# Layer 2's output projection as three rounded products, four heads at a time, on a software-pipelined cross-attention kernel

### What does this kernel compute?

```python
qh = _split_heads(jnp.einsum('bnq,qi->bni', x, Wq))
kh = _split_heads(jnp.einsum('bmc,ci->bmi', context, Wk))
vh = _split_heads(jnp.einsum('bmc,ci->bmi', context, Wv))
sim = jnp.einsum('hid,hjd->hij', qh, kh) * SCALE
mean = jnp.mean(sim, axis=-1, keepdims=True)
sim = (sim - mean) * ATTN_MATRIX_SCALE + mean
attn = jax.nn.softmax(sim, axis=-1)
out = jnp.einsum('hij,hjd->hid', attn, vh)
out = out.reshape(HEADS, b, n, DIM_HEAD).transpose(1, 2, 0, 3)
out = out.reshape(b, n, HEADS * DIM_HEAD)
return jnp.einsum('bni,iq->bnq', out, Wout) + bout
...
x = _layernorm(x + _L0_xattn_ref(x, ctx_768, ...), axis=-1)
```

### Which lines change?

The output projection uses the same three rounded products as the rest. `Wout` is split into high and low halves in the preparation of keys and values. ScalarE takes a head's high half out of `psO` (`out_high`, in its order behind the next unit's third exponential), and VectorE then subtracts it from `psO` for the low half, where it used to copy. The projection is done in two parts of four heads per tile: the first part's sum is added to `y`, the second part's to that. So there are twice as many output tiles of half the heads; two of them follow each other in TensorE's order in each of two steps out of four. `outT` holds 5 heads (two halves each) in place of 12.

```diff
         Wqf = s.sb("Wqf", [P, CT, INNER])
+        Wof = s.sb("Wof", [P, H2, C])
         total, bias = s.sb("total", [KP2, KT2]), s.sb("bias", [KP2, KT2])
...
         total_done, bias_done, ctxS_done = s.sem("total_done"), s.sem("bias_done"), s.sem("ctxS_done")
-        kv_ps, kv_hi, kv_lo, q_hi = s.sem("kv_ps"), s.sem("kv_hi"), s.sem("kv_lo"), s.sem("q_hi")
+        kv_ps, kv_hi, kv_lo, q_hi, Wo_hi = s.sem("kv_ps"), s.sem("kv_hi"), s.sem("kv_lo"), s.sem("q_hi"), s.sem("Wo_hi")
         pieces = [(j, min(P, J - j * P), n) for j in range(JT) for n in range(INNER // 512)]
...
                 sp.dma_start(Wqf[:, :, :], io["Wq2"].rearrange("(k p) d -> p k d", p=P)).then_inc(q_in, 16)
+                sp.dma_start(Wof[:, :, :], io["Wout"].rearrange("(h p) e -> p h e", p=P)).then_inc(Wout_in, 16)
                 sp.dma_start(w["xs"][:, :, :], x_prev[0:T, :].rearrange("(n p) c -> p n c", p=P)).then_inc(w_in, 16)
...
                 sp.dma_start(w["bout"][:, :], io["bout"].partition_broadcast(P)).then_inc(w_in, 16)
-                sp.wait_ge(kv_ps, items)
-                sp.dma_start(Wout[:, :, :], io["Wout"].rearrange("(h p) e -> p h e", p=P)).then_inc(Wout_in, 16)
                 sp.wait_ge(w_in, 48)
-                sp.wait_ge(Wout_in, 16)
...
                         nc.scalar.activation(Wq[0][:, :, :], Wqf[:, :, :], ACT.Copy).then_inc(q_hi, 1)
+                    if i == len(pieces) + H2:
+                        act.wait_ge(Wout_in, 16)
+                        nc.scalar.activation(Wout[0][:, :, :], Wof[:, :, :], ACT.Copy).then_inc(Wo_hi, 1)
                     act.wait_ge(kv_ps, i + 1)
...
                         nc.vector.tensor_tensor(Wq[1][:, :, :], Wqf[:, :, :], Wq[0][:, :, :].bitcast(F32), ALU.subtract)
+                    if i == len(pieces) + H2:
+                        dve.wait_ge(Wo_hi, 1)
+                        nc.vector.tensor_tensor(Wout[1][:, :, :], Wof[:, :, :], Wout[0][:, :, :].bitcast(F32), ALU.subtract)
                     dve.wait_ge(kv_hi, i + 1)
...
 RING, PT_RING = 3, 4
-OUT_RING = 12
+OUT_RING = 5
+PARTS = 2
+HP = H2 // PARTS
 ALL_CHUNKS = B * CHUNKS
 UNITS = ALL_CHUNKS * H2
-YSTEPS = range(2, 2 + TPC)
+YSTEPS = {2: (0, 1), 3: (2, 3)}
 XSTEPS = range(3, 3 + CT)
...
-                if what == "s" and part == 1 and u >= H2 and u % H2 in YSTEPS:
-                    order.append(("y", u // H2 - 1, u % H2 - YSTEPS.start))
-    return order + [("y", ALL_CHUNKS - 1, t) for t in range(TPC)]
+                if what == "s" and part == 1 and u >= HP:
+                    order += [("y", u // HP - 1, t) for t in YSTEPS.get(u % HP, ())]
+    return order + [("y", UNITS // HP - 1, t) for t in range(TPC)]
...
                  V=[keep.sb(f"V{i}", [P, JT, INNER], F32R) for i in range(2)],
-                 Wout=early["Wout"], prob=early["prob"], bout=keep.sb("bout", [P, C]), ident=keep.sb("ident", [P, P]),
+                 Wout=[keep.sb(f"Wout{i}", [P, H2, C], F32R) for i in range(2)], bout=keep.sb("bout", [P, C]), ident=keep.sb("ident", [P, P]),
                  nhalf=keep.sb("nhalf", [P, 1]), xs=keep.sb("xs", [P, NT, C]))
...
         with Scope(nc, "attn2") as s:
-            xn = s.sb("xn", [P, NT, C])
+            xn = early["Wout"]
             xT = [s.sb(f"xT{i}", [P, CT, T], F32R) for i in range(2)]
...
             pT = [s.sb(f"pT{i}", [P, PT_RING, CHUNK], F32R) for i in range(2)]
-            outT = s.sb("outT", [P, OUT_RING, CHUNK])
+            outT = [s.sb(f"outT{i}", [P, OUT_RING, CHUNK], F32R) for i in range(2)]
             y = xn
-            NS = CHUNKS * H2 * TPC
+            NS = 4 * TPC
             nmax = s.sb("nmax", [P, NS])
...
             y_ps = s.sem("y_ps")
-            pv_ps, o_done = s.sem("pv_ps"), s.sem("o_done")
+            pv_ps, o_hi, o_done, norm0_done = s.sem("pv_ps"), s.sem("o_hi"), s.sem("o_done"), s.sem("norm0_done")
             y_done, st_done, veps_done, rstd_done, ln_done = (
...
-                    def project_out(c, t):
-                        bank = take("y", c, t)
-                        pe.wait_ge(o_done, (c + 1) * H2)
-                        for h in range(H2):
-                            last = nc.tensor.matmul(bank[:, 0:C], outT[:, (c * H2 + h) % OUT_RING, t * P:(t + 1) * P], Wout[:, h, :],
-                                                    start=(h == 0), stop=(h == H2 - 1))
+                    def project_out(part, t):
+                        bank = take("y", part, t)
+                        pe.wait_ge(o_done, (part + 1) * HP)
+                        for u in range(part * HP, (part + 1) * HP):
+                            last = mm3(nc, bank[:, 0:C], [z[:, u % OUT_RING, t * P:(t + 1) * P] for z in outT],
+                                       [z[:, u % H2, :] for z in Wout], u % HP == 0, u % HP == HP - 1)
                         last.then_inc(y_ps, 1)
...
+                    def out_high(u):
+                        if not 0 <= u < UNITS:
+                            return
+                        act.wait_ge(pv_ps, block(u + 1, 0))
+                        if u >= OUT_RING:
+                            act.wait_ge(y_ps, TPC * ((u - OUT_RING) // HP + 1))
+                        nc.scalar.activation(outT[0][:, u % OUT_RING, :], psO[:, :], ACT.Copy).then_inc(o_hi, 1)
+
                     def q_high(u):
...
                         x_high(0, k)
-                    for s_ in range(-1, UNITS + 2):
+                    for s_ in range(-1, UNITS + 3):
                         exps(s_ - 1, 2)
+                        out_high(s_ - 3)
                         p_high(s_ - 2, 1)
...
-                        if H2 <= u < UNITS and u % H2 in YSTEPS:
-                            residual(u // H2 - 1, u % H2 - YSTEPS.start)
-                        if H2 <= u < UNITS and u % H2 == YSTEPS.stop:
+                        if HP <= u < UNITS:
+                            for t in YSTEPS.get(u % HP, ()):
+                                residual(u // HP - 1, t)
+                        if H2 <= u < UNITS and u % H2 == HP + 1:
                             layer_norm(u // H2 - 1)
...
                             return
-                        dve.wait_ge(pv_ps, block(u + 1, 0))
-                        if u >= OUT_RING:
-                            dve.wait_ge(y_ps, TPC * ((u - OUT_RING) // H2 + 1))
-                        nc.vector.tensor_copy(outT[:, u % OUT_RING, :], psO[:, :]).then_inc(o_done, 1)
-
-                    def residual(c, t):
+                        dve.wait_ge(o_hi, u + 1)
+                        nc.vector.tensor_tensor(outT[1][:, u % OUT_RING, :], psO[:, :], outT[0][:, u % OUT_RING, :].bitcast(F32),
+                                                ALU.subtract).then_inc(o_done, 1)
+
+                    def residual(part, t):
+                        c = part // PARTS
                         n = c * TPC + t
                         i = n % NT
-                        dve.wait_ge(y_ps, n + 1)
+                        dve.wait_ge(y_ps, part * TPC + t + 1)
                         dve.wait_ge(xb_done, TPC * (c + 1))
-                        nc.vector.tensor_tensor(y[:, i, :], ring[at["y", c, t] % RING][:, 0:C], xn[:, i, :], ALU.add).then_inc(y_done, 1)
-                        dve.wait_ge(y_done, n + 1)
+                        if part % PARTS > 0:
+                            dve.wait_ge(y_done, (part - 1) * TPC + t + 1)
+                        nc.vector.tensor_tensor(y[:, i, :], ring[at["y", part, t] % RING][:, 0:C], xn[:, i, :], ALU.add).then_inc(y_done, 1)
+                        if part % PARTS < PARTS - 1:
+                            return
+                        dve.wait_ge(y_done, part * TPC + t + 1)
                         nc.vector.bn_stats(stats[:, i, :], y[:, i, :]).then_inc(st_done, 1)
...
                         invert_sum(s_, 1)
+                        head_out(s_ - 2)
                         p_low(s_ - 1, 1)
...
                         invert_sum(s_, 3)
-                        head_out(s_ - 2)
                         p_low(s_ - 1, 2)
...
                     for t in range(TPC):
-                        residual(ALL_CHUNKS - 1, t)
+                        residual(UNITS // HP - 1, t)
                     layer_norm(ALL_CHUNKS - 1)
```

### What does the profiler show before the change?

How to read it: one execution, slowest core, us unless ns; L and a number is a source line. 1 busy time by engine, 2 the same in 40 slices (tenths; PEclk the granted TensorE clock), 3 DMA queues, 4 the chain that set the end, 5 groups by cost and what they waited for, 6 DMA issues and landing times. The chain is left out here.

```text
span 2242.8 us, 36335 instructions
## 1 busy us (share of the span) xinstructions
PE 1965.5 (88%) x13220; PEld 1473.5 (66%) x13220; DVE 1420.7 (63%) x3096; ACT 1173.5 (52%) x2121; POOL 349.2 (16%) x450
## 2 busy tenths in 40 slices
PE   8899978999999999999935888888888889739996
PEld 6788847888888888888824444444444444327775
DVE  1477645767777676777724566666766767327786
ACT  0344436868777686877701355555655555422331
POOL 0222100000000000000020112031030020114554
PEclk9899989999999999999966799989989989869998
DMA  4301010000000000000023212221221312040110
GB/s 145 93 14 67 34 62 27 11 1 20 11 11 19 1 20 1 11 10 1 11 80 60 48 30 39 48 67 28 45 39 31 53 30 49 6 133 29 57 39 28
DMA packets 69214, 84.60 MB, mean 38 GB/s; under 512 B 15064, under 2 KB 60208, under 8 KB 68784
## 3 DMA queue, kind: packets, MB, share of 16 engines
q1 hardware_dynamic: 67904, 81.56, 14.8%
q10 hardware_dynamic: 1136, 0.73, 0.1%
HBM read 40.04 MB, written 16.78 MB: 25 GB/s over the span
## 5 line engine op out<-in xcount | busy, mean ns | idle before, releaser
L1792 DVE TENSOR_REDUCE soft_mx<-soft_bank 128x1 f32<-128x512 f32 (+3 forms) x640 | 377.6, 632 | 137.1 <-PE soft_bank L1538 95.0
L1688 ACT ACTIVATE soft_pT<-soft_psS 128x1024 f32<-128x1024 f32 (+3 forms) x384 | 292.5, 811 | 170.7 <-PE soft_psS L1569 133.1
L1042 DVE TENSOR_TENSOR attn_pT<-attn_ring,attn_pT 128x512 fp32r<-128x512 f32 (+1 forms) x320 | 218.7, 684 | 134.0 <-ACT attn_pT L972 133.9
L972 ACT ACTIVATE attn_pT<-attn_ring 128x512 fp32r<-128x512 f32 (+1 forms) x320 | 194.2, 607 | 135.7 <-PE attn_ring L920 68.8
L1020 DVE TENSOR_REDUCE attn_nmax<-attn_psS 128x1 f32<-128x616 f32 x256 | 203.7, 796 | 53.3 <-PE attn_psS L83 51.7
L1528 PE MATMUL soft_bank<-keep_ks,soft_qs 48*128 48x512 f32 (+3 forms) x768 | 161.7, 441 | 80.7 <-DVE soft_mx L1792 59.4
L962 ACT ACTIVATE soon_prob<-soon_prob,attn_rinv 128x616 f32<-128x616 f32 x256 | 203.6, 831 | 0.0
L953 ACT ACTIVATE soon_prob<-attn_psS,attn_nmax 128x616 f32<-128x616 f32 x256 | 200.3, 787 | 3.9 <-DVE attn_nmax L1020 3.4
L1528 PEld LDWEIGHTS soft_bank<-keep_ks,soft_qs 48*128 48x128 f32 x768 | 75.7, 198 | 186.7 <-DVE soft_mx L1792 128.3
L920 PE MATMUL attn_ring<-keep_ident,soon_prob 128*128 128x128 f32 (+1 forms) x1280 | 191.2, 272 | 1.0 <-DVE attn_pT L1042 0.6
L1583 PE MATMUL soft_psO<-soft_pT,keep_V 128*32 128x512 f32 (+3 forms) x1536 | 177.7, 536 | 0.0
(11 more groups left out here) (297 smaller groups left out, 4236.5 us busy)
## 6 DMA issues: line engine op xcount, KB each, us to landing
soft_qs<-soft_qk SPq DMA_DIRECT2D x192, 64.0 KB, 2.3
keep_ks<-soft_qk SPq DMA_DIRECT2D x192, 64.0 KB, 2.4
x_layer<-attn_xn SPq DMA_DIRECT2D x12, 512.0 KB, 2.9
keep_xs<-x_layer SPq DMA_DIRECT2D x5, 1024.0 KB, 5.8
fold_x_all<-in_x SPq DMA_DIRECT2D x4, 1024.0 KB, 14.3
keep_xT<-in_xT SPq DMA_DIRECT2D x4, 1024.0 KB, 6.6
x_attended<-keep_xs SPq DMA_DIRECT2D x8, 512.0 KB, 3.3
keep_x<-x_attended SPq DMA_DIRECT2D x4, 1024.0 KB, 5.6
```

Source lines behind the costliest of these rows:

```text
L972: nc.scalar.activation(pT[0][0:rows, g % PT_RING, :], ring[at["p", u, j] % RING][0:rows, :], ACT.Copy).then_inc(p_hi, 1)
L1042: nc.vector.tensor_tensor(pT[1][0:rows, g % PT_RING, :], ring[at["p", u, j] % RING][0:rows, :], pT[0][0:rows, g % PT_RING, :].bitcast(F32) ...
L1688: nc.scalar.activation(pT[:, (2 * u + z) % 4, :, 0:wd], psS[z][:, :, 0:wd], ACT.Exp, scale=SCALE3).then_inc(exp_done, 1)
L1792: nc.vector.tensor_reduce(heads, bank[at[name] % RING3][:, 0:len(zs) * wd].rearrange("p (z w) -> p z w", w=wd), X, ALU.max).then_inc(dve_r ...
```

### How long did it take before?

| | before |
|---|---|
| median of 3 runs | 2246.32 us (2243.88 to 2250.24) |
| the profiled execution's own time | 2244.58 us |
| its span in the profile | 2242.8 us |
| TensorE busy over the span | 1965.5 us (88%) |
| VectorE busy | 1420.7 us (63%) |
| ScalarE busy | 1173.5 us (52%) |
| granted TensorE clock, mean | 0.931 of full speed |
| output projection (L936) | busy 115.3 us, 512 instructions |

### What did the forecast say?

The prediction took TensorE to bound layer 2, so savings and new waits count in full: 2246 - 30 + 58 + 102 = 2376 us, lowered to 2365 because waits may partly absorb each other, in a range of 2318 to 2405.

### Faster or slower?

Change in run time: +7.0%.

The changed kernel takes 2404.03 us (median of 4 runs, 2395.74 to 2413.69), the one before 2248.28 us beside it: a ratio of 1.0697 (95% interval 1.0652 to 1.0742), 7% slower.

What follows compares the result with a forecast made beforehand.

Steps and rivals of the forecast that it cites:

- The other way that it named: Layer 2: waits fall into slack ScalarE wins elsewhere, only the saving is left, 2218 us; faster by over 0.3% given 0.08.
- The wait in every unit: Before the fifth transposes, which want the second block's ring bank: a wait of 0.9 us, in 64 units 58 us.
- The waits around two tiles: Where two output tiles stand together: waits before the second tile and the query projection, 3.4 us in 30 units, 102 us.
- the second tile's wait: Second of two output tiles waits for the bank of the fourth block: 1.9 us in each of 30 units.
- The saving: Output projection on TensorE: 256 head tiles of rounded products save about 25 us, fewer switches perhaps 5 more.
- fewer switches between kinds of product: TensorE in layer 2 changes less often between the kinds of product, saving perhaps 5 us.
- The discount: Whole kernel: some waits may partly absorb each other, so the summed 2376 us was lowered to 2365.
- The raw sum: Whole kernel: 2246 less 30 saved, plus 58 and 102 of waits, 2376 us.

### Why was the prediction right, and where it was short?

The forecast was slower, at 2365 us in a range of 2318 to 2405. The kernel takes 2404.03 us in place of 2248.28. The direction and the mechanism held, but the sum was too low, and that the median lies 1 us inside the range was luck: two of its four runs, 2405.77 and 2413.69 us, lie outside. The other way that it named, that the waits fall into slack, TensorE stays busy and only the saving is left (put at 2218 us; its own terms, 2246 - 30, give 2216), did not come: between 1000 and 1100 us TensorE is busy 83.34 of 100 us, where it was 100.00.

**The main cause.** TensorE, which was busy for 100 of 100 us in the middle of layer 2, now waits there for banks of its ring of three PSUM banks, because instructions of ScalarE and VectorE that free them stand behind others that wait. Three waits of this kind recur, 138.6 us in the records of TensorE's waits (47.7 and 90.9), where there were 0.6. Reordering the instructions of the three engines at those three places, with no work taken away, brings 2404.03 down to 2254.39 us, a ratio of 1.0010 to the kernel before (0.9996 to 1.0024). The granted clock had no part in it: from 400 us to the end of layer 2 it was 1.00 in both kernels. Only in the layer's first stretch, up to 400 us, was it lower, 0.97 before and 0.93 after; there the first two units took 1.9 us more in all, whatever the cause.

**The wait in every unit: right, and to the size.** The forecast was 0.9 us before the fifth transposes in 64 units, since the head is taken out of PSUM between the value product and the reading of the second block. Units without output tiles went from 10.48 to 11.40 us, 0.92 more. The profile states the idle time as 0.72 us, since the product before it is drawn to its modelled end; start to start is what counts (915.22 to 916.24 us, where rounded products of this size start 0.14 apart). With the head taken out later, ScalarE's read behind the next exponential and VectorE's behind two more reciprocals, and nothing else changed, the unit is back at 10.48 us and the kernel takes 2332.21.

**The waits around two tiles: right, a little low.** The forecast was 1.9 us before the second tile and 1.5 before the query projection, 3.4 in 30 units. Units with two tiles take 6.45 us more than ordinary ones, of which 24 rounded products 0.117 us apart are 2.82, so that 3.6 are waits (109 us in place of the 102 forecast). When VectorE wrote the low half of the fourth block one row maximum earlier, and nothing else changed, the unit fell from 17.85 to 15.97 us and the kernel to 2344.88: 1.88 us for the second tile's wait, as forecast. What is left, 1.7 us before the query projection, was forecast at 1.5. With the two tiles moved behind the first value product, the unit took 15.42 us and the kernel 2333.80.

**The saving: a term of the sum mis-sized.** It was put at 30 us, 25 for the cheaper products and 5 for fewer switches between kinds of product. The trace gives 20. A tile of eight heads cost TensorE 3.45 us before (13.93 less 10.48, the switch included), not the 3.61 that the merged row draws, whose end runs past the next instruction's start; two tiles of four heads cost 2.82. That is 0.63 a tile, in 32 tiles 20 us. For the 5 us of switches the trace has no room: the 16 records of a plain float32 tile start 0.216 us apart, which makes 3.45 us, all that the tile cost.

**The discount: wrong.** The raw sum was 2376, and it was cut to 2365 because waits might absorb one another. They did not: in the changed kernel each has its forecast size or more. The timelines suggest why, though no run isolates it: in front of two of the three waits ScalarE stands still until the end of one of TensorE's own value products (1.61 us before it takes a head out, 2.56 before it reads the fifth block), so when TensorE is late ScalarE is late by as much and gains nothing on it. Six units besides, those in which both the next tokens' transposes and two tiles fall, take 19.3 us, 1 us more than 17.85 and the 0.44 of those transposes; the records show a wait for the query halves there, 4.3 us in six of them. This was not foreseen.

**What the rounded products are worth here.** With all three reorderings the kernel, at 2254.39 us, is level with the one before and not 20 us faster. The second output tile no longer waits, so the query projection behind it is reached earlier and waits for its bank again, 0.65 us in each of 30 units (13.95 - 10.48 - 2.82), 20 us in all.

**Together** in layer 2: 59 + 109 + 6 - 20 = +154, measured +156.5. Ahead of layer 2 the kernel gained 8.5 us, which the forecast left out: the output weights are now loaded at the start of the preparation and not at its end, and an idle stretch of TensorE before its first transposes fell from 6.9 to 2.3 us (that the one comes of the other is not shown; no run isolated it). Behind it the profiled execution lost 3.1, of which no cause is shown. The median is 8 us above the profiled execution; the runs' mean granted clocks lie between 0.926 and 0.936, the slowest run at the lowest.

The Trainium skill, "Perfetto Trace Analysis", section "Identifying the Most-Contended Engine", holds that the matmuls' busy time is a poor measure of how near TensorE is to its bound, since matmuls are pipelined. This case agrees. The output projection's groups by line, for 430 to 1250 us of the changed kernel, read:

```profile
L81 PE MATMUL attn_ring<-keep_Wout,attn_outT 128*128 128x256 f32 x216 | 63.6, 294 | 43.3 <-DVE attn_pT L1059 43.3
L82 PE MATMUL attn_ring<-keep_Wout,attn_outT 128*128 128x256 f32 x216 | 60.6, 281 | 0.0
L83 PE MATMUL attn_ring<-keep_Wout,attn_outT 128*128 128x256 f32 x216 | 60.6, 280 | 0.0
```

That is 184.8 us "busy" for 648 products of 0.28 us each, against 115.3 for all 512 records before, although the products start 0.117 us apart and the work shrank. The same page of the Trainium skill, "Perfetto Trace Analysis", says in its section "Optimization Strategy" that the same gap, repeated for a stretch, can mean that buffers are too few. The gaps here are waits for one of three banks, as it says, but they closed from 138.6 to 10.9 us with the same three banks, by the order of the instructions. Whether a fourth bank would have closed them too was not run.

### What carries over to other kernels?

- Before a new instruction goes into an engine's fixed order, write down when what it waits for is done. If that is later than the place is reached, everything behind it moves too, and what counts is the first buffer behind it that the full engine wants: 0.60 us of work cost 0.92 us in each of 64 units at one place and nothing at another, one exponential later. Look again after each such repair: with the second tile on time, the wait behind it came back.
- When a ring is used more often by shorter pieces, each piece covers less of the time until the bank three places back is free. Count back the ring's length from every new item, and ask what its reader is waiting for.
- Take costs as start-to-start distances of whole units with and without the piece (13.93 less 10.48), not as drawn durations.

### What was not expected of the hardware?

- A rounded product of 256 columns starts 0.117 us after the one before, also where each brings weights of its own. A plain float32 one took 3.45 / 8 = 0.43 us, 3.7 times as long, so that three rounded products cost 0.35 against 0.43: a gain of somewhat under a fifth. The Trainium skill, "FP8 and Floating Point Precision", section "TensorE Precision Notes", gives true float32 four passes through the array; the 3.7 measured here is a little less.
- After a wait the first rounded product takes about 0.1 us longer until the next starts: in a pair of tiles the first product after the wait starts at 902.90 and the next at 903.12, 0.22 us apart in place of 0.12. From 400 to 1130 us every second tile that waits shows the same. In the kernel with all three reorderings that tile does not wait, and its first product takes 0.12 us; a query product behind a wait takes 0.34 us in place of 0.23. The rows of the pair:

```profile
902.90 0.39 PE L81 MATMUL attn_ring<-keep_Wout,attn_outT 128*128 128x256 f32 x1 [1.61 <-DVE attn_pT L1059]
...
903.12 0.28 PE L82 MATMUL attn_ring<-keep_Wout,attn_outT 128*128 128x256 f32 x1
903.12 0.19 PEld L83 LDWEIGHTS attn_ring<-keep_Wout,attn_outT 128*128 128x128 f32 x1
903.24 0.28 PE L83 MATMUL attn_ring<-keep_Wout,attn_outT 128*128 128x256 f32 x1
```
